# Gated cross attention on one core: the first transfer as two, its products in halves of 256 columns

## What was changed

The transfer of head 0 is issued as two: the 256 columns of weights with x of batches 0 and 1 (256 KB), then x of batches 2 and 3 (128 KB), each with a semaphore. ScalarE makes the high part of each pair of batches after its own transfer, VectorE the low part. TensorE runs `first_pair(0)` and `first_pair(1)`, six matmuls of 256 columns each, where it ran the six matmuls of 512 columns of `first_q(0)`. The semaphores of the other chunks count one less. The number of matmuls on constants stays nine.

```diff
--- before.py
+++ after.py
@@ -113,6 +113,7 @@
 
 
         ld_head = [sem(f"ld_head{c}") for c in range(DC)]
+        ld_head0_rest = sem("ld_head0_rest")
         ld_wc = [sem("ld_wc0"), sem("ld_wc1"), sem("ld_wc23")]
         ld_wx = [sem("ld_wx01"), sem("ld_wx23")]
         ld_wt = sem("ld_wt")
@@ -123,7 +124,7 @@
         stored = [sem(f"stored{b}") for b in range(GB)]
 
         w_hi_done, w_lo_done = sem("w_hi_done"), sem("w_lo_done")
-        w0_hi_done = sem("w0_hi_done")
+        w0_hi_done, xt0_hi_done, xt0_lo_done = sem("w0_hi_done"), sem("xt0_hi_done"), sem("xt0_lo_done")
         wc_hi_done, wc_lo_done = sem("wc_hi_done"), sem("wc_lo_done")
         wx_hi_done, wx_lo_done = sem("wx_hi_done"), sem("wx_lo_done")
         wa_hi_done, wa_lo_done = sem("wa_hi_done"), sem("wa_lo_done")
@@ -202,7 +203,7 @@
                     if first:
                         sp.wait_ge(xt1_lo_done, GB)
                     else:
-                        sp.wait_ge(xt_lo_done, GB * (g + 1))
+                        sp.wait_ge(xt_lo_done, GB * (g + 1) - 1)
                     load_xt(g + 3, 1 - p)
                 if left > 2:
                     sp.wait_ge(mt_lo_done, g + 1)
@@ -217,7 +218,9 @@
                     load_m(g + 2)
                 store(g, 1)
 
-            load_head(0)
+            first, second = slice(0, E + 2 * S), slice(E + 2 * S, HEAD)
+            sp.dma_start(head_raw[:, 0, first], head[0][:, first]).then_inc(ld_head[0], 16)
+            sp.dma_start(head_raw[:, 0, second], head[0][:, second]).then_inc(ld_head0_rest, 16)
             load_wc(0, slice(0, 1))
             load_head(1)
             load_head(2)
@@ -234,7 +237,8 @@
             sp.wait_ge(mt0_lo_done, 1)
             load_mt(1)
             sp.dma_start(bias[:, :], b_gate.partition_broadcast(P)).then_inc(ld_bias, 16)
-            sp.wait_ge(xt_lo_done, DC)
+            sp.wait_ge(xt_lo_done, DC - 1)
+            sp.wait_ge(xt0_lo_done, 2)
             load_rows(0, 0)
             sp.dma_start(gain[:, :], norm_w.partition_broadcast(P)).then_inc(ld_gain, 16)
             sp.wait_ge(m0_lo_done, 1)
@@ -390,10 +394,15 @@
                 act.activation(squares[:, 1, cols], row[:, 1, cols], ACT.Square, scale=SCALE,
                                accum_out=half_sq[:, :]).then_inc(sq_done, 1)
 
+            def split_first_head():
+                act.wait_ge(ld_head[0], 16)
+                hi(xt_hi[:, 0, 0, 0:2], xt0_raw[:, 0, 0:2]).then_inc(xt0_hi_done, 1)
+                act.wait_ge(ld_head0_rest, 16)
+                hi(xt_hi[:, 0, 0, 2:4], xt0_raw[:, 0, 2:4]).then_inc(xt0_hi_done, 1)
+
             def split_head(c):
                 act.wait_ge(ld_head[c], 16)
-                if c:
-                    hi(w_hi[:, c, :], w_raw[:, c, :]).then_inc(w_hi_done, 1)
+                hi(w_hi[:, c, :], w_raw[:, c, :]).then_inc(w_hi_done, 1)
                 hi(xt_hi[:, 0, c], xt0_raw[:, c]).then_inc(xt_hi_done, 1)
 
             def split_wc(c):
@@ -408,7 +417,7 @@
                 act.wait_ge(a_sum_done, b + 1)
                 hi(a_hi[:, b], a_sum[:, b]).then_inc(a_hi_done, 1)
 
-            split_head(0)
+            split_first_head()
             split_wc(0)
             split_head(1)
             split_head(2)
@@ -475,7 +484,7 @@
                 return dve.tensor_tensor(dst, src, high.bitcast(F32), ALU.subtract)
 
             def split_xt(g, p, b):
-                dve.wait_ge(xt_hi_done, GB * (g - 1) + b + 1)
+                dve.wait_ge(xt_hi_done, GB * (g - 1) + b)
                 lo(xt_lo[:, p, :, b], xt_raw[:, p, :, b], xt_hi[:, p, :, b]).then_inc(xt_lo_done, 1)
 
             def split_mt(g):
@@ -492,13 +501,20 @@
                     lo(q_lo[:, k], ps_q[k][:, :].rearrange("p (b s) -> p b s", b=GB),
                        q_hi[:, k]).then_inc(q_lo_done, 1)
 
+            def split_first_head():
+                dve.wait_ge(ld_head[0], 16)
+                dve.tensor_copy(w_hi[:, 0, :], w_raw[:, 0, :]).then_inc(w0_hi_done, 1)
+                dve.wait_ge(w0_hi_done, 1)
+                lo(w_lo[:, 0, :], w_raw[:, 0, :], w_hi[:, 0, :]).then_inc(w_lo_done, 1)
+                for i in range(2):
+                    pair = slice(2 * i, 2 * i + 2)
+                    dve.wait_ge(xt0_hi_done, i + 1)
+                    lo(xt_lo[:, 0, 0, pair], xt0_raw[:, 0, pair], xt_hi[:, 0, 0, pair]).then_inc(xt0_lo_done, 1)
+
             def split_head(c):
-                if c:
-                    dve.wait_ge(w_hi_done, c)
-                else:
-                    dve.wait_ge(w0_hi_done, 1)
+                dve.wait_ge(w_hi_done, c)
                 lo(w_lo[:, c, :], w_raw[:, c, :], w_hi[:, c, :]).then_inc(w_lo_done, 1)
-                dve.wait_ge(xt_hi_done, c + 1)
+                dve.wait_ge(xt_hi_done, c)
                 lo(xt_lo[:, 0, c], xt0_raw[:, c], xt_hi[:, 0, c]).then_inc(xt_lo_done, 1)
 
             def split_wc(c):
@@ -713,9 +729,7 @@
                 add_bias(g, 3)
                 weigh(g, 3)
 
-            dve.wait_ge(ld_head[0], 16)
-            dve.tensor_copy(w_hi[:, 0, :], w_raw[:, 0, :]).then_inc(w0_hi_done, 1)
-            split_head(0)
+            split_first_head()
             split_wc(0)
             split_head(1)
             split_head(2)
@@ -766,7 +780,7 @@
                 if first:
                     pe.wait_ge(a_sum_done, 1)
                 else:
-                    pe.wait_ge(xt_lo_done, GB * g)
+                    pe.wait_ge(xt_lo_done, GB * g - 1)
                     pe.wait_ge(a_sum_done, GB * g - 2)
                 for k in range(EC):
                     if first and k:
@@ -778,19 +792,30 @@
                                        (xt_hi[:, p, c], xt_lo[:, p, c]), c == 0, c == DC - 1)
                     last.then_inc(q_made, 1)
 
+            def first_pair(i):
+
+                pair, cols = slice(2 * i, 2 * i + 2), slice(2 * i * S, (2 * i + 2) * S)
+                pe.wait_ge(w0_hi_done, 1)
+                pe.wait_ge(xt0_hi_done, i + 1)
+                for k in range(EC):
+                    pe.matmul(ps_q[k][:, cols], w_hi[:, 0, chunk(k)], xt_hi[:, 0, 0, pair], start=i == 0, stop=False)
+                pe.wait_ge(w_lo_done, 1)
+                for k in range(EC):
+                    pe.matmul(ps_q[k][:, cols], w_lo[:, 0, chunk(k)], xt_hi[:, 0, 0, pair], start=False, stop=False)
+                pe.wait_ge(xt0_lo_done, i + 1)
+                for k in range(EC):
+                    pe.matmul(ps_q[k][:, cols], w_hi[:, 0, chunk(k)], xt_lo[:, 0, 0, pair], start=False, stop=False)
+
             def first_q(c):
 
-                if c:
-                    pe.wait_ge(w_hi_done, c)
-                else:
-                    pe.wait_ge(w0_hi_done, 1)
-                pe.wait_ge(xt_hi_done, c + 1)
-                for k in range(EC):
-                    pe.matmul(ps_q[k][:, :], w_hi[:, c, chunk(k)], xt_hi[:, 0, c], start=c == 0, stop=False)
+                pe.wait_ge(w_hi_done, c)
+                pe.wait_ge(xt_hi_done, c)
+                for k in range(EC):
+                    pe.matmul(ps_q[k][:, :], w_hi[:, c, chunk(k)], xt_hi[:, 0, c], start=False, stop=False)
                 pe.wait_ge(w_lo_done, c + 1)
                 for k in range(EC):
                     pe.matmul(ps_q[k][:, :], w_lo[:, c, chunk(k)], xt_hi[:, 0, c], start=False, stop=False)
-                pe.wait_ge(xt_lo_done, c + 1)
+                pe.wait_ge(xt_lo_done, c)
                 for k in range(EC):
                     last = pe.matmul(ps_q[k][:, :], w_hi[:, c, chunk(k)], xt_lo[:, 0, c], start=False, stop=c == DC - 1)
                     if c == DC - 1:
@@ -909,7 +934,8 @@
             for _ in range(WARM_UP):
                 pe.matmul(ps_gate[0][:, :], ones[:, 0:P], ones[:, :], start=True, stop=True)
 
-            first_q(0)
+            first_pair(0)
+            first_pair(1)
             fold(0)
             first_q(1)
             first_q(2)
```

## What the kernel has to compute

```python
memory_proj = einsum('bme,de->bmd', memory, W_mem)
scores = einsum('bnd,bmd->bnm', hidden_states, memory_proj) / sqrt(D)
attn = softmax(scores, axis=-1)
memory_context = einsum('bnm,bmd->bnd', attn, memory_proj)
gate_input = concatenate([hidden_states, memory_context], axis=-1)
gate = sigmoid(einsum('bnf,df->bnd', gate_input, W_gate) + b_gate)
fused = hidden_states + gate * memory_context
return rmsnorm(fused, norm_w)
```

## Where the time went without the edit

| | before |
|---|---|
| time, median of 3 runs | 269.15 us |
| time of the profiled execution | 269.0 us |
| its span in the profile | 267.1 us |
| TensorE matmul busy | 260.4 us (97%) |
| VectorE busy | 210.8 us (79%) |
| ScalarE busy | 124.0 us (46%) |
| TensorE's share of the chain that ended last | 93% |
| TensorE busy share in the first 40th of the span (0 to 6.7 us) | 8 tenths |

### Its profile

One profiled execution on the slowest core, in us unless ns is written; L12 is line 12 of the kernel. 1 busy time (PEld: TensorE's weight loads), 2 busy tenths in 40 slices (PEclk: granted clock), 3 DMA queues, 4 the chain that ended last, 5 costly groups with the idle time before them and its releaser, 6 DMA issues.

```text
span 267.1 us, 3832 instructions
## 1 busy us (share of the span) xinstructions
PE 260.4 (97%) x1277; PEld 218.8 (82%) x1277; DVE 210.8 (79%) x359; ACT 124.0 (46%) x281; POOL 31.2 (12%) x71
## 2 busy tenths in 40 slices
PE   8999999999999999999999999999999999999991
PEld 4888888888888888888888888888888888888891
DVE  3788999898878786896968968887868978677564
ACT  3885654453463454452454534534545424343322
POOL 1000002210021111210112100201112101111120
PEclk9999999999999999999999999999999999999999
DMA  6998932407731293306623184402533051112112
GB/s 206 410 419 322 415 115 74 167 0 269 283 118 40 98 371 125 118 2 226 286 79 118 39 342 168 131 26 110 204 118 118 2 236 56 63 42 79 39 40 80
DMA packets 15998, 41.08 MB, mean 154 GB/s; under 512 B 1776, under 2 KB 5616, under 8 KB 14064
## 3 DMA queue, kind: packets, MB, share of 16 engines
q1 hardware_dynamic: 15840, 40.77, 40.2%
q10 hardware_dynamic: 144, 0.13, 0.1%
HBM read 30.67 MB, written 10.22 MB: 153 GB/s over the span
## 4 chain that ended last, share of the span: by engine, by line
PE 93%; DVE 2%; issue 2%; ACT 1%; POOL 0%; POOLq 0%; DVEq 0%
PE ps_gate L752 15%; PE ps_gate L753 15%; PE ps_gate L754 15%; PE ps_ctx L752 6%; PE ps_ctx L754 6%; PE ps_ctx L753 6%; PE ps L758 6%; PE ps L759 6%; PE ps L752 5%; PE ps L754 5%; PE ps L753 5%; PE ps_gate L910 1%; PE ps L792 1%; PE ps L789 1%; PE ps L795 1%
## 5 line engine op out<-in xcount | busy, mean ns | idle before, releaser
L752 PE MATMUL ps_gate<-wx_hi,xt_hi 128*128 128x512 f32 (+1 forms) x128 | 49.7, 388 | 0.0
L753 PE MATMUL ps_gate<-wx_lo,xt_hi 128*128 128x512 f32 (+1 forms) x128 | 49.5, 387 | 0.0
L754 PE MATMUL ps_gate<-wx_hi,xt_lo 128*128 128x512 f32 (+1 forms) x128 | 49.4, 386 | 0.0
L348 ACT ACTIVATE row<-row 128x512 f32<-128x512 f32 x31 | 19.6, 631 | 49.4 <-DVE row L565 49.4
L273 POOL TENSOR_TENSOR safe_sq<-mean_sq,eps 128x1 f32<-128x1 f32 x31 | 9.9, 320 | 225.2 <-ACT squares L342 225.2
L342 ACT ACTIVATE squares<-row 128x512 bf16<-128x512 f32 x31 | 19.5, 630 | 32.8 <-DVE row L579 32.8
L572 DVE SCALAR_TENSOR_TENSOR row<-row,ps_ctx 128x512 f32<-128x512 f32 x31 | 21.2, 685 | 15.6 <-ACT row L348 15.4
L565 DVE TENSOR_TENSOR row<-ps_gate,bias 128x512 f32<-128x512 f32 x31 | 21.2, 683 | 12.8 <-PE ps_gate L754 12.1
L754 PEld LDWEIGHTS ps_gate<-wx_hi,xt_lo 128*128 128x128 f32 x128 | 24.0, 188 | 5.0
L752 PEld LDWEIGHTS ps_gate<-wx_hi,xt_hi 128*128 128x128 f32 x128 | 24.1, 188 | 4.5
L753 PEld LDWEIGHTS ps_gate<-wx_lo,xt_hi 128*128 128x128 f32 x128 | 24.1, 188 | 4.3
(11 more groups left out here) (113 smaller groups left out, 529.0 us busy)
## 6 DMA issues: line engine op xcount, KB each, us to landing
x_rows<-x_dram SPq DMA_DIRECT2D x8, 1024.0 KB, 5.0
out_dram<-result SPq DMA_DIRECT2D x31, 256.0 KB, 2.0
xt_raw<-x_t_dram SPq DMA_DIRECT2D x7, 1024.0 KB, 7.1
mt_raw<-mem_t_dram SPq DMA_DIRECT2D x8, 512.0 KB, 7.7
m_raw<-mem_dram SPq DMA_DIRECT2D x8, 512.0 KB, 3.3
blocks_dram<-spare SPq DMA_DIRECT2D x7, 256.0 KB, 2.0
spare<-blocks_dram SPq DMA_DIRECT2D x28, 64.0 KB, 1.9
x_rows<-head_dram SPq DMA_DIRECT2D x4, 384.0 KB, 5.6
```

The source lines that it names most:

```text
L348: act.activation(row[:, b % 2], row[:, b % 2], ACT.Tanh, scale=0.5).then_inc(tanh_done, 1)
L752: pe.matmul(dst, left[0], right[0], start=first, stop=False)
L753: pe.matmul(dst, left[0], right[1], start=False, stop=False)
L754: return pe.matmul(dst, left[1], right[0], start=False, stop=end)
```

## Measured

About level: a run takes 0.39% more time than it did.

| | before | after |
|---|---|---|
| time, median | 268.85 us (6 runs, 268.43 to 269.19) | 270.01 us (6 runs, 269.62 to 270.13) |
| ratio to before, 95% interval | | 1.0039 (1.0029 to 1.0050) |
| time of the profiled execution | 269.0 us | 270.05 us |
| its span | 267.1 us | 268.3 us |
| TensorE matmul busy | 260.4 us | 260.8 us |

The change made the kernel slower by 0.39%, which is 1.05 us by the ratio. The forecast was "within 0.2%".

A forecast was written before the change was run, and what follows sets the result against it. The prediction took TensorE, already fed, to bound the kernel where the change acts. Its terms, -0.05 + 0.1 + 0.15 = +0.2 us, took 269.15 to 269.35 us, range 268.9 to 269.85 us.

The forecast's parts named there:

- An earlier landing frees nothing of size, 0 to 0.1 us.: Start, first product: earlier landing of the first two batches gains 0 to 0.1 us, since matmuls on constants stand in front.
- The halved products cost 0.1 us.: Products of chunk 0: twelve matmuls of 256 columns instead of six of 512 add 0.1 us, all on the path.
- wc 0 slips by 0.1 to 0.4 us, slack takes part of it, and 0.15 us stalls TensorE.: First fold: one more SyncE issue delays wc 0's landing 0.1 to 0.4 us; slack absorbs 0.1 to 0.15 us, the rest stalls.
- The later heads have more slack.: Heads behind wc 0: they start 0.4 us later but have more slack than wc 0; no separate cost given.
- Nothing after 20 us changes.: Kernel after 20 us: no change of its own; an early shift of TensorE reaches the end, as it carries 93% of the chain.
- The strongest way to slower: 269.9 us, by wc 0 and head 1 slipping in full.: Start: wc 0 and head 1 slip the full 0.42 us, folds and second chunk stall, 269.9 us; slower by over 0.2%: chance 0.20.

## Review

### Why the prediction was wrong

The measured outcome, +1.05 us (ratio 1.0039), has two causes of similar size. The extra DMA issue in front of wc 0, the first chunk of the gate weights, costs about 0.6 us at the start: with head 0 sent as two transfers and nothing else changed the kernel took 0.65 us more, and the changed kernel without the later gap 0.62 us more. The other 0.4 to 0.5 us is a gap in VectorE just before its first block transpose of the softmax output, near 41 us. It comes from one VectorE instruction more ahead of it: a single fill of one column, added to the kernel before, measured +0.48 us, and one waiting instruction fewer in front of that transpose in the changed kernel took its excess from 1.05 to 0.62 us. The sum of the two separate effects, 0.65 + 0.48 = 1.13 us, agrees with 1.05 us within the intervals, which are about 0.3 us either way.

**"An earlier landing frees nothing of size, 0 to 0.1 us."** Right. ScalarE had the first part at 3.53 us, and before the change the whole transfer at 3.59 us. Over all the profiled kernels the whole transfer landed at 3.57 to 3.73 us and the first of two parts at 3.38 to 3.61 us. The Trainium skill, "DMA: Bandwidth & Descriptors", section "Anatomy of one DMA — SWDGE (gpsimd) path", gives a transfer that GpSimd issues a fixed cost of about 2.0 us beside the part that grows with its bytes. SyncE issues the transfers here, and the trace agrees in kind: 384 KB were there 2.84 us after the issue, 256 KB 2.78 us and 128 KB 2.6 us after it.

**"The halved products cost 0.1 us."** Too much by the traces. At the low rate two matmuls of 256 columns took as long as one of 512: the pairs of short ones start 0.43 us apart (timeline after), and two long ones take 0.86 us (timeline before).

```profile
5.43 0.63 PE L807 MATMUL ps<-xt_lo,w_hi 128*128 128x256 f32 x2
5.86 0.63 PE L801 MATMUL ps<-xt_hi,w_hi 128*128 128x256 f32 x2
```

```profile
5.43 1.05 PE L792 MATMUL ps<-xt_hi,w_lo 128*128 128x512 f32 x2
...
6.29 0.86 PE L795 MATMUL ps<-xt_lo,w_hi 128*128 128x512 f32 x2
```

With head 0 in one transfer and only the products and splits halved, the kernel took 0.51 us more, where the one VectorE instruction alone gives 0.48 us; a remainder of 0.1 us could not be told from noise in these times.

**"wc 0 slips by 0.1 to 0.4 us, slack takes part of it, and 0.15 us stalls TensorE."** This was the right mechanism and the wrong size, and it is the first step that failed. The issue slipped by 0.47 us (1.19 to 1.66 us), the landing by 0.68 us in the changed kernel (ScalarE took wc 0 at 5.93 instead of 5.25 us) and by 0.42 us with the two transfers alone. In this pair of profiles the slack was larger than the 0.1 to 0.15 us that the prediction read from a weight load: the low part of wc 0 was ready at 6.59 us and the first matmul that needs it began only at 6.99 us. So of the 0.68 us about half was absorbed, and that matmul began 0.34 us late, at 7.33 us; behind the wait it also took longer and ended 0.45 us late. TensorE was late by 0.72 us at the transposes of group 0.

**"The later heads have more slack."** This part of the same step failed too. Head 1, the second chunk of weights with its x, was there for ScalarE at 7.90 instead of 7.00 us: 0.90 us late, about twice the 0.47 us by which its issue slipped. TensorE's first two products with it took 0.68 us instead of 0.45 us, and behind them it was 0.71 us late. In the three profiled kernels with unchanged transfers head 1 was there at 6.10, 6.29 and 7.00 us, in the five with two transfers ahead of wc 0 at 7.46 to 7.98 us. With the second part of head 0 issued behind wc 0 instead, at the same time of issue for head 1, it had landed by 6.48 us. So its lateness is more than that of the issue; what makes up the rest is open.

The slack also differs from one execution to the next. In the profiles before and after, the products of chunk 0 ran at 0.43 us for 512 columns, the level of 1.2 GHz (512 columns / 0.43 us). In the kernel before with one fill more on VectorE they ran at 0.23 us each, the level of 2.4 GHz with a little between them, and there the unchanged order of transfers already left TensorE waiting 0.35 us for wc 0. The granted clock in the windows of these stretches reads 1.00 in both, so the rate shows only in the spacing. TensorE had been busy with the matmuls on constants since 0.78 us in both. Where TensorE is early in this way, nothing absorbs a later landing. One pair of profiles is therefore no measure of the loss. But the direction holds in all nine: the transposes of group 0 started at 21.69, 21.87 and 22.26 us with unchanged transfers, and at 22.55 to 23.09 us in the six kernels with one issue more.

**"Nothing after 20 us changes."** This is the second step that failed, a term put at nothing without a reason, and the one by which the time left the range. The late start alone would have given about 269.5 us (268.85 + 0.65), inside it. In all nine kernels the first block transpose has a gap of 0.53 to 0.55 us where 63 VectorE instructions are recorded ahead of it, and none where there are 62. In the kernel before, the last operand of the product that needs this transpose was ready at 50.63 us and TensorE began the product at 50.78 us, so there was no slack for the gap.

The gap is a pause of VectorE's instruction stream at a fixed place. In the changed kernel the instruction that waits for the transpose's operand was done at 41.36 us, and the transpose began at 41.84 us. In the kernel before the transpose followed its waiting instruction at once, and the pause came behind it: the transpose began at 40.66 us, and the next recorded instruction, which only waits, at 41.14 us, while the 0.71 us of the transpose still ran (instructions of that line from 40 to 42 us, with the start of the first and last):

```profile
L571 DVEq EVENT_SEMAPHORE  x1: 21/21/21, 41.1 to 41.1; - x1
```

In eight of the nine kernels such a pause lies between the 63rd and the 64th recorded instruction, whose starts are 0.47 to 0.51 us apart. It costs something only where the 64th is the transpose. In the ninth, the changed kernel with one waiting instruction fewer, the 64th follows 0.01 us behind the 63rd (the transpose, at 41.23 us).

What the pause waits for is argued, not shown. No semaphore explains it, and a code load runs at that moment (DMA of the changed kernel, 41.1 to 41.7 us, packets, MB, share):

```profile
q14 instruction: 1, 0.01, 3.6%
```

The kernel before has such a load at its own place, between 40.4 and 41.1 us, where it begins just ahead of the transpose and ends while it runs:

```profile
q14 instruction: 1, 0.01, 4.9%
```

In all eight kernels with the pause, such a load of 8192 bytes is over 0.04 to 0.35 us before the pause is. In the ninth, without the pause, such loads begin at 40.56 and 41.10 us, the first while VectorE still computes what it will transpose. The reading that fits is a border of two blocks of code: with 62 instructions ahead, the transpose is the last one in front of the border and its 0.71 us hide the load; with 63 it is the first one behind it and waits. The Trainium skill, "Runtime: NRT & Kernel Launch", section "Instruction fetch mechanics", says that an engine's instruction memory is refilled in blocks while it runs, and that crossing a border is "mostly hidden". Here it is hidden at one position of the code and costs about 0.5 us at the next. No run shows which engine that load belongs to.

**"The strongest way to slower: 269.9 us, by wc 0 and head 1 slipping in full."** This stall did happen, and it was given too little weight; by itself it is worth about 0.6 us. That its 269.9 us lies close to the measured 270.01 us is luck, since the gap at 41 us, which it does not name, makes up the rest.

### What to carry to other kernels

Look at what an added issue stands in front of, not only at what it brings: here it saved 0.06 us for the first operand, put the issues behind it back by 0.47 us, and brought head 1 0.9 us later. Don't take slack from one profile of a stretch in which TensorE's rate is still changing; the same transfers left no slack in an execution where it rose earlier. When the instruction count of an engine changes, look for a new gap without a semaphore behind it, far from the edit: see whether the waiting instruction in front of it is long done, and test it with one idle instruction more or less before blaming the change.

### What was not expected of the hardware

- One VectorE instruction more, run at 0.82 us while VectorE was idle, cost 0.48 us (ratio 1.0018, interval 1.0007 to 1.0028); the gap that it made lies 39 us later.
- TensorE's rate rose at different moments of the start: a pair of products of chunk 0 took 0.85 us in the profile before and 0.46 us in that of the same kernel with one fill more, with the same matmuls on constants in front.
- A second wait in front of ScalarE's first copy moved the load of its table from 0.74 us to 3.81 us, and its 1.28 us came onto the path.
- The order of two issues moved landings by more than the 0.47 us between them: with the second part of head 0 issued behind wc 0 instead of in front of it, wc 0 landed at 4.24 instead of 5.91 us and head 1 at 6.48 instead of 7.88 us.
- Moving wc 0 back to its old place did not bring the start back: ScalarE got the second part of head 0 at 5.43 us, and as it takes its copies in order, it reached wc 0 at 5.74 us.
